# Expert layer, second half: other buffers for results and residual rows, and work moved between ScalarE, VectorE and GpSimd

### What does this kernel compute?

```python
# x: 8 x 4096 x 1024, one sequence per core; no heads, the width is 1024
x = _layernorm(x + attn(x))          # softmax(q k^T / 32) v, then W_out
grouped = x.reshape(8, 256, 16, 1024)             # groups of 16 tokens
logits = einsum('...btd,des->...btes', grouped, controller) + tie   # 16 x 4 = 64 experts
perm = (logits == max over the 16 tokens)         # one token per group and expert
sel = einsum('...btd,...btes->...besd', grouped, perm)
inner = relu(einsum('...besd,desf->...besf', sel, f1) + bias)       # 64 wide
inter = einsum('...besf,esfd->...besd', inner, f2)
out = einsum('...besd,...btes->...btd', inter, perm)
return _layernorm(x + out)
```

### Which lines change?

- `rectify` lays `inner` out by blocks of tokens (`b` outermost), and `product2` reads it there, so that a block's part of `inner` is no longer read after period 4b+3.
- `finish2` writes normalised second halves to three buffers while it finishes block 0 and to five in blocks 1 and 2 (parts of `inner` no longer read, and `ctrlb`), instead of to the two halves of `wcrow`.
- Residual rows of tiles before 56 go to four slots in `wcrow`, instead of two in `ctrlb`, and are loaded four ahead.
- The first halves are normalised by GpSimd instead of VectorE.
- Evacuations of `product2`: in period 0 VectorE has every second one as before; in periods 1 and 2 it has two of eight (it had four); from period 3 on it has the last of eight, placed behind the statistics (it had none).

```diff
--- before.py
+++ after.py
@@ -631,7 +631,7 @@
             q = C if (pl // 2) % 2 == 0 else VE
             q.wait(f1_tok[ec * 8 + 7, True], d_fb)
             src = PS[:, 2048 + pl * 256:2048 + (pl + 1) * 256].rearrange("p (g b i) -> p g b i", g=2, b=4)
-            dst = A[:, INN + pr * 256:INN + (pr + 1) * 256].rearrange("p (b g i) -> p g b i", g=2, b=4)
+            dst = A[:, INN:INN + 8192].rearrange("p (b r g i) -> p r g b i", b=4, r=32, g=2)[:, pr]
             if q is C:
                 tok = act(dst, src, AF.Relu, bias=FBT[:, pr:pr + 1])
             else:
@@ -660,7 +660,7 @@
                     T.wait(f2_ld[pr // 4], in_tok[pr])
                     lo, hi = 64 * r, 64 * r + 64
                     done = mm(PS[64 * h:64 * h + 64, (b0 + r) * 512 + m * 256:(b0 + r) * 512 + (m + 1) * 256],
-                              A[lo:hi, INN + pr * 256 + b * 64:INN + pr * 256 + (b + 1) * 64],
+                              A[lo:hi, INN + b * 2048 + pr * 64:INN + b * 2048 + (pr + 1) * 64],
                               V[lo:hi, pr * 1024 + dq * 256:pr * 1024 + (dq + 1) * 256],
                               m == 0, m == 1, mark=(m == 1 and h == 1 and r == 1))
         s_tok[j, k] = done
@@ -699,12 +699,12 @@
     def hrv(m):
         if m >= 56:
             return A[:, INP[1] + (m - 56) * 512:INP[1] + (m - 55) * 512]
-        return CB[:, (m % 2) * 512:(m % 2 + 1) * 512]
+        return WC[:].bitcast(BF16)[:, (m % 4) * 512:(m % 4 + 1) * 512]
 
     def load_hr(m):
         b, i, half, t = place(m)
-        SP.wait(lgm_tok[NT - 1], sw_tok[15] if m >= 56 else co_tok[m - 2] if m >= 2 else None)
-        hr_ld[m] = dma(SP, "hr%d" % (m % 2 if m < 56 else m - 54), hrv(m), hsp_d[t * 128:(t + 1) * 128, half * 512:(half + 1) * 512])
+        SP.wait(c_tok[NT - 1], sw_tok[15] if m >= 56 else co_tok[m - 4] if m >= 4 else None)
+        hr_ld[m] = dma(SP, "hr%d" % (m % 4 if m < 56 else m - 52), hrv(m), hsp_d[t * 128:(t + 1) * 128, half * 512:(half + 1) * 512])
 
     def combine(m):
         b, i, half, t = place(m)
@@ -716,8 +716,8 @@
             done = mm(bank(bk)[32 * k:32 * k + 32, :], PC[:, t * 128 + k * 32:t * 128 + (k + 1) * 32],
                       vals[:, 2 * i + k // 2, :, k % 2], False, True, mark=(k == 3), tile_position=(0, 32 * k))
         co_tok[m] = done
-        if m + 2 < 56:
-            load_hr(m + 2)
+        if m + 4 < 56:
+            load_hr(m + 4)
 
     def stats2(m):
         b, i, half, t = place(m)
@@ -764,19 +764,33 @@
                 second = A[:, i * 1024:(i + 1) * 1024].bitcast(F32)
                 C.wait(sh_tok[t // 4], sw_tok[14])
             else:
-                second = WC[:, (m % 2) * 512:(m % 2 + 1) * 512]
-                C.wait(sh_tok[t // 4], y_dma[last_second[m % 2]] if last_second[m % 2] else c_tok[NT - 1])
-                last_second[m % 2] = m
+                if b == 0:
+                    place_y = i % 3
+                else:
+                    place_y = homes_taken[0] % 5
+                    homes_taken[0] += 1
+                second = homes[place_y]
+                C.wait(sh_tok[t // 4], home_used[place_y])
+                C.wait(lgm_tok[NT - 1], s_tok[3, 7], s_tok[7, 7] if b else None)
             po_tok[m] = act(second, bank(bk), AF.Identity, scale=BN[:, RS + i:RS + i + 1], bias=BN[:, SH + i:SH + i + 1])
             SP.wait(po_tok[m])
-            y_dma[m] = dma(SP, "yb%d" % (m % 2 if m < 56 else m - 54), y_d[t * 128:(t + 1) * 128, 512:1024], second)
-            VE.wait(sh_tok[t // 4], po_tok[m - 8])
-            first_tok[m] = ve(ts, first, first, BN[:, o:o + 1], BN[:, RS + i:RS + i + 1], ALU.subtract, ALU.mult)
+            y_dma[m] = dma(SP, "yb%d" % (place_y if m < 56 else m - 51), y_d[t * 128:(t + 1) * 128, 512:1024], second)
+            if m < 56:
+                home_used[place_y] = y_dma[m]
+            GP.wait(sh_tok[t // 4], po_tok[m - 8])
+            first_tok[m] = GP.mark(lambda e, f=first, o=o, i=i: e.tensor_scalar(
+                f, f, BN[:, o:o + 1], BN[:, RS + i:RS + i + 1], ALU.subtract, ALU.mult))
             GP.wait(first_tok[m])
             y_dma[m - 8] = dma(GP, "ya%d" % i, y_d[t * 128:(t + 1) * 128, 0:512], first)
         bank_free[bk] = po_tok[m]
 
-    last_second = [None, None]
+
+    homes = [A[:, INN + k * 1024:INN + (k + 1) * 1024].bitcast(F32) for k in (0, 1)]
+    homes += [CB[:].bitcast(F32)]
+    homes += [A[:, INN + k * 1024:INN + (k + 1) * 1024].bitcast(F32) for k in (2, 3)]
+    home_used = [None] * 5
+    homes_taken = [0]
+
 
     SP.wait(v_T)
     d_tie[0] = dma(SP, "tie", LGF[:, 128:264], tie_d)
@@ -895,8 +909,8 @@
 
 
 
-    load_hr(0)
-    load_hr(1)
+    for m in range(4):
+        load_hr(m)
     product2(0, 0)
     for j in range(17):
         make, new, old = j < 16, j >= 3, j >= 4
@@ -907,7 +921,8 @@
         for k in range(8):
             if make:
                 product2(*((j, k + 1) if k < 7 else (j + 1, 0)))
-                product2_out(j, k, VE if j < 3 and k % 2 == 0 else C)
+                if j < 3 or k < 7:
+                    product2_out(j, k, VE if (j == 0 and k % 2 == 0) or (0 < j < 3 and k in (4, 6)) else C)
             if k == 0 and norm:
                 shift2(g)
             if k == 2 and j > 0:
@@ -922,6 +937,8 @@
         if new:
             for i in range(4):
                 stats2((j - 3) * 4 + i)
+            if make:
+                product2_out(j, 7, VE)
 
     for m in range(56, 60):
         combine(m)
```

### Where does the old version spend its time?

The page is one execution under the profiler, slowest core; times in us unless marked ns, Lnnn a source line. Parts: engine busy times, 40 slices in busy tenths (PEclk is TensorE's granted clock), DMA queues, the critical chain, the costliest instruction groups (busy, mean ns, idle before and its releaser), DMA issues.

```text
span 1584.1 us, 24496 instructions; the slowest of 8 cores (1576.7 to 1584.1 us)
## 1 busy us (share of the span) xinstructions
PE 1439.6 (91%) x8688; PEld 676.5 (43%) x8688; DVE 771.7 (49%) x1493; ACT 491.7 (31%) x826; POOL 102.5 (6%) x169
## 2 busy tenths in 40 slices
PE   6799989999999999999999999999999799677762
PEld 2344434444444444444444444444444577522210
DVE  2244424534534543553443543454465466876773
ACT  3321011121221222112112112122112377688871
POOL 0000000000000000000000000000010221000111
PEclk9899999999999999999999999999999899865655
DMA  9773023635553462453653464453243845014443
GB/s 289 229 241 119 1 55 67 93 67 87 108 86 74 80 127 57 84 86 68 118 88 61 85 122 73 77 106 65 54 94 67 262 166 184 24 58 140 151 157 129
DMA packets 223959, 170.30 MB, mean 108 GB/s; under 512 B 175296, under 2 KB 191824, under 8 KB 222816
## 3 DMA queue, kind: packets, MB, share of 16 engines
q1 hardware_dynamic: 216144, 134.32, 36.0%
q0 software_dynamic: 7552, 34.40, 10.1%
q10 hardware_dynamic: 144, 0.01, 0.0%
HBM read 118.62 MB, written 41.94 MB: 101 GB/s over the span
## 4 chain that ended last, share of the span: by engine, by line
PE 80%; DMA 8%; ACT 4%; issue 3%; DVE 3%; SPq 1%; ACTq 0%; DVEq 0%; POOL 0%; POOLq 0%
PE ps L128 80%; ACT arenaA L137 3%; DMA ctrlb<-hsp 2%; DMA arenaA<-arenaA 2%; DMA vw<-wvt 1%; DMA vw<-wo 1%; DMA vw<-wqt 1%; DVE arenaA L142 1%; DVE bnbuf L148 1%; DMA xT<-hsp 1%; SPq L124 0%; DVE small L143 0%; DVE xT L689 0%; DVE small L146 0%; DMA y<-wcrow 0%
## 5 line engine op out<-in xcount | busy, mean ns | idle before, releaser
L128 PE MATMUL ps<-xT,arenaA 128*128 128x512 bf16 x2560 | 565.5, 380 | 12.3 <-ACT arenaA L137 11.3
L128 PE MATMUL ps<-vw,arenaA 128*128 128x512 bf16 (+1 forms) x3072 | 521.1, 376 | 39.7 <-ACT arenaA L137 24.7
L128 PEld LDWEIGHTS ps<-xT,arenaA 128*128 128x128 bf16 x2560 | 247.5, 98 | 307.2 <-issue 18.8
L128 PEld LDWEIGHTS ps<-vw,arenaA 128*128 128x128 bf16 (+1 forms) x3072 | 227.5, 108 | 322.1 <-issue 80.6
L137 ACT ACTIVATE arenaA<-ps,small 128x1024 bf16<-128x1024 f32 x128 | 141.5, 1110 | 517.1 <-DVE small L144 517.1
L146 DVE TENSOR_REDUCE small<-ps 128x1 f32<-128x512 f32 x256 | 175.8, 687 | 244.0 <-PE ps L128 243.8
L137 ACT ACTIVATE arenaA<-ps 128x512 bf16<-128x512 f32 (+2 forms) x312 | 217.1, 768 | 99.3 <-PE ps L128 86.7
L128 PE MATMUL ps<-arenaA,xT 128*128 128x128 bf16 (+1 forms) x1536 | 189.8, 275 | 13.6 <-ACT arenaA L137 8.9
L145 DVE SCALAR_TENSOR_TENSOR arenaA<-ps,small,arenaA 128x1024 f32<-128x1024 f32 x64 | 82.2, 1284 | 188.6 <-PE ps L134 140.9
L128 PEld LDWEIGHTS ps<-arenaA,xT 128*128 128x128 bf16 x1536 | 110.7, 98 | 92.8 <-issue 28.0
L142 DVE CAST arenaA<-ps 128x512 bf16<-128x512 f32 (+1 forms) x136 | 95.0, 734 | 73.5 <-PE ps L128 72.6
(11 more groups left out here) (62 smaller groups left out, 573.9 us busy)
## 6 DMA issues: line engine op xcount, KB each, us to landing
vw<-xt SPq DMA_DIRECT2D x32, 512.0 KB, 11.7
arenaA<-x SPq DMA_DIRECT2D x32, 512.0 KB, 6.8
f1b<-f POOLq DMA_DIRECT2D x32, 256.0 KB, 5.9
hsp<-arenaA POOLq DMA_DIRECT2D x32, 256.0 KB, 3.8
f2b<-f POOLq DMA_DIRECT2D x32, 256.0 KB, 5.7
arenaA<-f1b SPq DMA_DIRECT2D x32, 256.0 KB, 3.2
vw<-f2b SPq DMA_DIRECT2D x8, 1024.0 KB, 6.0
y<-arenaA POOLq DMA_DIRECT2D x32, 256.0 KB, 4.1
```

The source lines that it names most:

```text
L128: fn = lambda e, o=out, l=lhsT, r=rhs, a=first, z=last, k=kw: e.matmul(o, l, r, start=a, stop=z, **k)
```

### How fast was the old version?

| | us |
|---|---|
| median of 3 runs | 1587.29 (1585.19 to 1593.75) |
| the profiled execution, its own time | 1585.64 |
| span of its slowest core (all: 1576.7 to 1584.1) | 1584.1 |
| busy: PE | 1439.6 |
| busy: DVE / ACT / POOL | 771.7 / 491.7 / 102.5 |

### What did the forecast say?

The prediction took ScalarE, not TensorE, to set the pace in the last 215 us, with VectorE full before that. Gains of 3.5 (first stretch), 13 (full periods) and 3.5 (tail, net) made 20 us: 1567 us, range 1557 to 1577.

### Did it help?

The edit hardly moved the run time (-0.4%).

| | before | changed |
|---|---|---|
| median, 10 runs each, us | 1587.12 | 1580.23 |
| ratio, 95% interval | | 0.996 (0.9947 to 0.9974) |
| first to last transpose, us | 161.4 | 145.9 |
| last transpose to the end, us | 46.2 | 57.6 |

About 7 us faster, where 20 were forecast. The two lower lines are medians over the eight cores: the time from the start of the first `swap` to the start of the last one (16 in all), and from there to the end of the core's span. The periods gained 15.5 us, about the 16.5 forecast for them, and the tail lost 11.4. (The first transpose starts 2 us earlier in the median; no run looks into that.) Every time given for a kernel is the median of all its executions, while a ratio leaves out those in which half of the chip ran at a lower clock and took longer.

What follows compares the result with a forecast made beforehand.

Steps and rivals of the forecast that it cites:

- The sign: Whole kernel: faster at 0.90, same 0.06, slower 0.04.
- the price of GpSimd's normalisation: Tail: last four on GpSimd, about 1.04 us plus 0.55 issue each, in series, 6.4 us; about 2.5 us comes back.
- The prediction's way to a slower kernel: Kernel's end: float32 normalisation takes some 4 us, eight in series end the kernel, about 1596 us; slower 0.04.
- The other half of that way: GpSimd's float32 normalisation also slows the 4.4 us transposes beside it; part of the way to about 1596 us.
- Periods: Before the last transpose: 3.5 us from the first stretch plus 13 us from thirteen full periods.
- the first periods: First stretch, VectorE full: its 1.21 us evacuations fall from 12 to 8, ScalarE takes them; 4.8 us off, 3.5 counted.
- the thirteen full ones: Full periods: ScalarE gives up thirteen 1.04 us evacuations and its 8.5 us buffer wait; 147 us become about 134.
- VectorE's relief: Full periods: VectorE gives up 24 normalisations of 0.54 us, takes 13 x 1.21, so needs about 111 us.
- The tail's residual rows: Tail: TensorE's 8.3 us wait for a residual row shrinks as four slots queue the load earlier; about 6 us go.

### Why was the prediction wrong?

The forecast was 1567 us, faster; it came out at 1580.23, ratio 0.996. The sign was right, the size was not.

**Main cause.** The change gains 15.5 us up to the last transpose and gives 11.4 us back behind it, because GpSimd, which now normalises all first halves, ends the kernel with eight of them in series: 2.07 us each, and 1.20 to 1.34 us until the next one starts (0.56 to 0.68 of waiting, 0.6 for issuing the store), 26.7 us from the first start to the last issue. In all nine traces the span of the slowest core ends 15.3 to 16.9 us after the last store is issued, so what moves that issue moves the end. With only these eight given back to VectorE the stretch behind the last transpose falls from 57.6 to 41.5 us, and the kernel to 1568.14 (0.9831 of the kernel before). With only these eight given to GpSimd in the old kernel it grows from 46.2 to 63.2, and the kernel to 1607.59 (1.0103).

**The step that failed: the price of GpSimd's normalisation.** The prediction took 1.04 us from GpSimd's nearest operation, a bf16 product of two tensors over 512 elements a partition, and counted four in series, the last ones: with 0.55 us of issue each 6.4 us, of which it put 2.5 in the sum. (Less four of VectorE's 0.54 us that is 4.2; the step from there to 2.5 is not given.) The real one, float32 with two factors per partition in place, took twice the 1.04 us, a piece with its wait and its issue 3.3 us instead of 1.6, and all eight stood in series, since the first four (13 us) were far from done when the last four became ready. So 6.4 us became 26.7. The term was 16.3 us (57.6 us behind the last transpose against 41.3 with all of them on VectorE). That is 13.8 us more than forecast, and the miss is 13.2. The prediction's way to a slower kernel was this same series with 4 us a piece: the mechanism was seen, and the sum was given a lower price and a lower count. The other half of that way, that GpSimd slows VectorE's transposes, did not come: they took 4444 ns, 4441 before. The Trainium skill, GPSIMD Engine Reference, section 4.1 "Engine selection", says that GpSimd does one-input elementwise work at roughly line rate. The traces disagree for this operation, one tensor and two factors per partition: 2072 ns on GpSimd against 536 on VectorE.

**Periods: right size, wrong reason.** The forecast was 3.5 us for the first periods, where VectorE gives up four evacuations (copies of a piece of `product2` out of PSUM), and 13 us for the thirteen full ones, chiefly since ScalarE, the busiest engine, gives up thirteen. Measured were 1.9 us from the first to the fourth transpose (25.3 to 23.4) and 13.6 from there to the last (136.1 to 122.5). But with the new division of the evacuations alone the old kernel stayed at 1.0004, and taking the division out of the changed one (with the last eight normalisations on VectorE in both) cost 1.2 us, none of it behind the fourth transpose. ScalarE was 87% busy and yet not the limit: two rings of two buffers each held the periods back. In one, TensorE adds a residual row, its buffer (slot) is reloaded (2.2 us from issue to landing, 128 KB), and the row after the next waits for it. In the other, ScalarE writes a normalised second half to a buffer (its home), it is stored (3.5 us), and the result after the next waits. What is saved on an engine comes back as longer waits: with the new division alone, ScalarE's for a home went from 8.5 to 11.8 us, TensorE's for residual rows from 7.6 to 11.1, and ScalarE waited 6.2 us for VectorE's statistics where it had not. The runs, by the time from first to last transpose:

| buffers changed in the old kernel | us | gain |
|---|---|---|
| none | 161.4 | |
| residual slots (2 to 4) | 154.7 | 6.7 |
| homes (2 to 3 and 5), 24 normalisations on GpSimd | 165.4 | none |
| both, 24 normalisations on GpSimd | 147.1 | 14.3 |
| both, 24 normalisations on GpSimd, and the new division of evacuations | 145.9 | 15.5 |
| none, but the new division of evacuations | 165.2 | none |

The kernel before itself moved a few us from chip to chip (with a change in the tail alone its periods measured 164.2), so the 4 us of loss in the third and in the last row count as none. Homes and slots together are worth 7.6 us more than the slots alone, while the homes alone gave nothing; that is more than this scatter. The 24 normalisations share two of these steps with the homes, but were worth 0.2 us where they were tried by themselves. A possible reason why the rings hold each other, seen in one trace and not tested by a run: SyncE issues the loads of one and the stores of the other in one order, and with the homes alone the loads on the chain of waits took 2.0 to 2.3 us, but 3.4 to 3.6 where such a store had just been issued. TensorE's idle time in front of residual rows, 7.6 us in the periods, had looked too small to matter; the chain of waits, where these loads had 15.5% of the periods (about 25 us), came nearer.

**The clock went with it.** From first to last transpose of the slowest core the mean granted clock was 0.61 before, 0.55 with the homes alone, 0.63 with the slots alone, 0.69 with both kinds of buffers and 0.74 in the changed kernel: TensorE alternated between its two levels, 1.2 and 2.4 GHz, and had more of the higher one where it waited less. One piece of `product2` took 0.64 us at the lower and 0.41 at the higher. How much of the 14.3 us is the wait itself and how much the clock that came back with it was not separated.

**VectorE's relief was worth nothing.** With all 32 normalisations back on VectorE the periods took 146.1 us against 145.9 and the kernel 1564.76 us (0.9825), level with the kernel in which GpSimd kept 24 of them. VectorE had the time to spare, so the price paid in the tail bought nothing. VectorE was busy 135.2 of 146.5 us there, 92%, and still not the limit.

**The tail's residual rows: right.** The forecast was 6 us, since the last loads of the periods no longer stand behind eight that wait for the last transpose. With the four slots alone in the old kernel the stretch behind the last transpose went from 46.2 to 40.9 us.

### What carries over to other kernels?

Before moving work to GpSimd, price that very operation (type, operands) and count how many stand in series behind the last dependency: in steady periods a slow engine hides, at the end every one is paid. And when an engine is 87% busy, look whether a ring of two buffers sets the pace before unloading it: read the chain of waits rather than the engine's own idle time, and lengthen all rings together. A part tried alone can mislead, since here one lengthened ring showed nothing until the other was lengthened too.

### What did the hardware show?

GpSimd's float32 `tensor_scalar` over 128x512, in place, took 2063 to 2076 ns in all 32 cases on the slowest core, in the periods beside a busy VectorE and in the tail alone:

```profile
L781 POOL TENSOR_SCALAR arenaA<-arenaA,bnbuf x32: 2063/2072/2076, 1417.7 to 1558.4; 128x512 f32<-128x512 f32 x32
```

VectorE's transposes kept 4444 ns beside it (4441 before). The Trainium skill, GPSIMD Engine Reference, section 3 "Performance versus the Vector engine", gives GpSimd and VectorE the same arithmetic throughput in float32, which the 2072 and 536 ns for one operation do not show. Its section 3.1 "Elementwise — side-by-side cycle accounting" gives 769 ns for a best case of 512 elements; this one took 2.7 times that.
